# Transposing the gated output of a Mamba-2 layer with a DMA in place of TensorE

### What is the reference?

```
xn   = layernorm(x)
proj = xn @ in_proj_w                    # gate, (x, B, C), dt
xBC  = silu(causal_conv4(proj[x, B, C]) + conv_bias)
dt   = softplus(dt + dt_bias);  A = -exp(A_log)
state_t = state_{t-1} * exp(dt_t * A) + dt_t * x_t * B_t
y_t     = state_t . C_t + x_t * D
yn  = y * rsqrt(mean(y*y over the 512 channels of a group) + eps) * norm_weight * silu(gate)
out = x + yn @ out_proj_w + ffn(xn)
```

### What was edited?

The eight transposes on TensorE and the VectorE copy are taken out. ScalarE issues one DMA transpose of all of `z16`, [128, 1024] in float16, straight into `zT16`. It stands after the first four decay exponentials of the next chunk and ahead of the last evictions of this one; the last of these exponentials now also waits for the split z and for the output matmuls two chunks back. TensorE waits for the DMA's semaphore (`zt_full`, 16 per transfer) ahead of the first output half, and the square on ScalarE that overwrites half of `z16` waits for the transfer too.

```diff
-        p_zT = p_x[:].bitcast(F16).rearrange("p (h i t) -> p h i t", h=2, i=XT)
...
@@ ScalarE, decay_exps
                 for h in range(4):
                     i = 4 * b + h
+                    if b == 0 and h == 3:
+                        at_least(act, z_split, k)
+                        at_least(act, out_done, 2 * (k - 1))
                     last = nc.scalar.activation(dec[:, i, :], p_dec[:, h * P:(h + 1) * P], ACT.Exp,
...
+            def gated_transposes(k):
+
+                if isinstance(k, int) and k == STEPS * 8 - 1:
+                    act.wait_ge(z_split, k + 1)
+                    at_least(act, out_done, 2 * k)
+                nc.scalar.dma_start_transpose(zT16[:].rearrange("p x i t -> p (x i) t"),
+                                              z16[:].rearrange("p x n -> p (x n)")).then_inc(zt_full, 16)
...
                         act.wait_ge(y_done, k + 1)
-                        at_least(act, ztr_done, k)
+                        at_least(act, zt_full, 16 * k)
...
                             decay_exps(k + 1, s if c < NC - 1 else 1 - s, (c + 1) % NC, 0)
+                        gated_transposes(k)
                         for q in units(3):
                             unit_out(v + 1, q, k)
...
@@ VectorE
-            def zt_out(k):
-
-                dve.wait_ge(ztr_done, k + 1)
-                at_least(dve, out_done, 2 * k)
-                nc.vector.tensor_copy(zT16[:], p_zT).then_inc(zt_evac, 1)
...
-                        if not first:
-                            zt_out(k - 1)
...
@@ TensorE
-            def gated_transposes(k):
-
-                pe.wait_ge(z_split, k + 1)
-                for x in range(2):
-                    for i in range(XT):
-                        last = nc.tensor.transpose(p_zT[:, x, i, :], z16[:, x, i * P:(i + 1) * P], ident16[:])
-                last.then_inc(ztr_done, 1)
...
-                        at_least(pe, zt_evac, k - 1)
+                        at_least(pe, xs_ready, k)
...
-                        if not first:
-                            pe.wait_ge(xs_ready, k + 1)
-                            gated_transposes(k - 1)
                         fill(1)
                         if not first:
-                            pe.wait_ge(zt_evac, k)
+                            pe.wait_ge(zt_full, 16 * k)
                             out_half(k - 1, 0, j if s == 0 and c == 1 else None)
...
-            gated_transposes(STEPS * 8 - 1)
-            pe.wait_ge(zt_evac, STEPS * 8)
+            pe.wait_ge(zt_full, 16 * STEPS * 8)
```

More of the change, by code:

```diff
@@ L561, in main_loop @@
         state_full, state_stored = sem("state_full"), sem("state_stored")
-        proj_done, xtr_done, misc_done, dec_done, inter_done, snew_done, intra_done, ztr_done, out_done = (
+        proj_done, xtr_done, misc_done, dec_done, inter_done, snew_done, intra_done, out_done = (
             sem(n) for n in ("proj_done", "xtr_done", "misc_done", "dec_done", "inter_done", "snew_done",
-                             "intra_done", "ztr_done", "out_done"))
+                             "intra_done", "out_done"))
         la_tr = sem("la_tr")
@@ L572, in main_loop @@
         la_ready, sg_ready = sem("la_ready"), sem("sg_ready")
-        cw_ready, halo_in, conv_step, conv_done, bc_split, dtx_done, dx_split, t_done, ydx_done, wx_split, g_done, g_split, st_scaled, st_done, st_split, y_done, z_done, var_done, z_split, zt_evac, acc_done = (
+        zt_full = sem("zt_full")
+        cw_ready, halo_in, conv_step, conv_done, bc_split, dtx_done, dx_split, t_done, ydx_done, wx_split, g_done, g_split, st_scaled, st_done, st_split, y_done, z_done, var_done, z_split, acc_done = (
             sem(n) for n in ("cw_ready", "halo_in", "conv_step", "conv_done", "bc_split", "dtx_done",
                              "dx_split", "t_done", "ydx_done", "wx_split", "g_done", "g_split", "st_scaled",
-                             "st_done", "st_split", "y_done", "z_done", "var_done", "z_split", "zt_evac", "acc_done"))
+                             "st_done", "st_split", "y_done", "z_done", "var_done", "z_split", "acc_done"))
         wx_done, skip_done, rstd_done, mhalf_ready = (sem(n) for n in ("wx_done", "skip_done", "rstd_done", "mhalf_ready"))
@@ L1044, in _ @@
             steps(dve, body)
-            zt_out(STEPS * 8 - 1)
             for b in range(2):
```

### What does the profiler show before the change?

One profiled execution on the slowest core, in us unless ns is written; L12 is line 12 of the kernel. 1 busy time (PEld: TensorE's weight loads), 2 busy tenths in 40 slices (PEclk: granted clock), 3 DMA queues, 4 the chain that ended last, 5 costly groups with the idle time before them and its releaser, 6 DMA issues.

```text
span 3358.6 us, 56267 instructions
## 1 busy us (share of the span) xinstructions
PE 3187.0 (95%) x19484; PEld 1582.4 (47%) x19484; DVE 2531.6 (75%) x4158; ACT 1901.1 (57%) x3481; POOL 341.2 (10%) x406
## 2 busy tenths in 40 slices
PE   6997999999999999999999899999999999999996
PEld 3553444444444444444444444444444444444443
DVE  5665687878788787878788687878788787878775
ACT  2102566656566565656666465656566565656663
POOL 0000001101011010101111001101011010101101
PEclk8998999999999999999999999999999999999997
DMA  4423111102010111101013211102010111102001
GB/s 154 163 70 137 48 49 49 49 25 68 31 45 31 50 49 50 49 32 61 31 70 107 99 49 50 49 25 68 31 45 31 50 49 50 49 26 67 31 7 54
DMA packets 55248, 188.96 MB, mean 56 GB/s; under 512 B 6400, under 2 KB 10624, under 8 KB 54272
## 3 DMA queue, kind: packets, MB, share of 16 engines
q1 hardware_dynamic: 54912, 184.72, 16.1%
HBM read 153.57 MB, written 31.13 MB: 55 GB/s over the span
## 4 chain that ended last, share of the span: by engine, by line
PE 53%; DVE 17%; issue 11%; ACT 8%; DVEq 1%; DMA 0%; ACTq 0%; POOL 0%; SPq 0%; POOLq 0%
PE m_ps L1054 49%; DVE m_conv L923 4%; DVE W_hl L888 3%; ACT m_dec L761 2%; ACT W_hl L710 2%; DVE m_dec L990 2%; DVE m_y L1023 1%; DVE m_dtx L978 1%; PE m_ps L1109 1%; DVE m_conv L919 1%; DVE m_xs L1029 1%; PE m_ps L1091 1%; ACT m_z L844 1%; DVE m_wx L993 1%; PE m_ps L1105 1%
## 5 line engine op out<-in xcount | busy, mean ns | idle before, releaser
L1054 PE MATMUL m_ps<-xn_hl,W_hl 128*128 128x512 f16 x4608 | 1053.4, 381 | 15.5 <-PEq L80 15.5
L1054 PE MATMUL m_ps<-W_hl,m_zT 128*128 128x512 f16 x3072 | 714.6, 383 | 17.3 <-DVE m_zT L941 15.1
L1054 PE MATMUL m_ps<-W_hl,xn_hl 128*128 128x512 f16 x3072 | 694.2, 379 | 0.0
L1054 PEld LDWEIGHTS m_ps<-xn_hl,W_hl 128*128 128x128 f16 x4608 | 440.1, 98 | 513.5 <-issue 26.1
L1054 PEld LDWEIGHTS m_ps<-W_hl,m_zT 128*128 128x128 f16 x3072 | 299.4, 99 | 393.2 <-DVE m_zT L941 24.3
L1054 PEld LDWEIGHTS m_ps<-W_hl,xn_hl 128*128 128x128 f16 x3072 | 292.8, 98 | 339.7
L923 DVE SCALAR_TENSOR_TENSOR m_conv<-m_raw,m_cwg,m_conv 128x512 f32<-128x512 f32 x576 | 433.0, 752 | 22.1
L949 DVE SCALAR_TENSOR_TENSOR m_acc<-m_ps,m_norms,m_acc 128x512 f32<-128x512 f32 x256 | 191.4, 748 | 249.0 <-PE m_ps L1054 248.8
L761 ACT ACTIVATE m_dec<-m_ps,m_rec 128x128 f32<-128x128 f32 x1024 | 291.0, 366 | 32.0 <-PE m_ps L1109 30.5
L842 ACT ACTIVATE m_z<-m_y 128x512 f16<-128x512 f32 x128 | 80.7, 630 | 345.1 <-DVE m_y L1023 345.1
L871 POOL TENSOR_TENSOR m_dtx<-m_dtx,m_rec 128x512 f32<-128x512 f32 x128 | 133.6, 1043 | 1108.7 <-DVE m_dx L981 1108.7
(11 more groups left out here) (140 smaller groups left out, 4092.2 us busy)
## 6 DMA issues: line engine op xcount, KB each, us to landing
stage_w<-in_w_proj SPq DMA_DIRECT2D x160, 512.0 KB, 3.6
stage_w<-in_w_out SPq DMA_DIRECT2D x64, 512.0 KB, 4.9
p_xrow<-in_x SPq DMA_DIRECT2D x16, 512.0 KB, 4.5
part_scratch<-p_orow SPq DMA_DIRECT2D x16, 512.0 KB, 2.9
m_acc<-part_scratch SPq DMA_DIRECT2D x4, 2048.0 KB, 9.1
out<-m_acc SPq DMA_DIRECT2D x4, 2048.0 KB, 6.7
stage_w<-in_w_base SPq DMA_DIRECT2D x8, 512.0 KB, 4.4
xn_scratch<-xn_hl SPq DMA_DIRECT2D x2, 2048.0 KB, 11.2
```

Of the source, the lines that this page charges most:

```text
L1054: last = nc.tensor.matmul(out, lhs(a), rhs(b), start=first and n == 0, stop=stop and n == 2)
```

### How fast was the old version?

| What | Value |
|---|---|
| Time, median of 3 | 3358.5 us (3355.14 to 3363.74) |
| Profiled execution, its span | 3358.6 us |
| TensorE matmul (PE) busy | 3187.0 us (95%), 19484 instructions |
| TensorE weight load (PEld) busy | 1582.4 us (47%) |
| VectorE (DVE) busy | 2531.6 us (75%) |
| ScalarE (ACT) busy | 1901.1 us (57%) |
| GpSimd (POOL) busy | 341.2 us (10%) |
| Chain that ended last | PE 53%, DVE 17%, issue 11%, ACT 8% |
| DMA | 188.96 MB, mean 56 GB/s, all issued from the sync engine's queue |

### Did it help?

The edit cost 2.8% of the run time.

The changed kernel takes 3449.18 us (median of 4 runs, 3446.37 to 3469.8) against 3359.07 us for the kernel before: ratio 1.0283, 95% interval 1.0255 to 1.0312. It is slower by 90 us, where 45 us faster was forecast; the range ended at 3440 us.

The account below looks back on a forecast made before the run. TensorE was taken to bound the main loop, busy for 3187.0 of 3358.6 us. From 3358.5 us, 95 us of gain came off and 50 us for ScalarE held by issuing was added: 3314 us, range 3262 to 3440.

Parts of the forecast that it names:

- cost side: The added DMA transpose per chunk on ScalarE's queue: 43 chunks at 1.2 us, 50 us added.
- ScalarE held by the issue: Issuing the transpose holds ScalarE 1 to 1.5 us before the eviction of B; about a third of 128 chunks pay, 50 us.
- gain side: TensorE transposes removed, 78 to 82 us, plus 15 us from VectorE's copy and waits: about 95 us less at best.
- The flight of the transpose: Issue to landing of the DMA transpose: estimated close to the 4.4 us available, so stalls in part of the chunks.
- the slack of 4.4 us: In the chunk shown, from the decay exponentials' end to the output matmuls' need: some 4.4 us for issue and landing.
- The other side that the prediction named: Issue holds ScalarE or flight overruns the slack by 2 us in 110 chunks: 220 us, about 3480 us; chance of slower 0.35.

### Why was the prediction wrong?

The main cause of the 90 us: the DMA transposes run beside other DMA traffic in two chunks of every eight, and the collisions stop TensorE. They cost 3.5 us in the chunk behind the loop's jump and 3.6 us in the fifth chunk of a step, 45 and 47 us over 13 of the 16 steps (without the first, the last and the one that reloads the accumulator). Taking the collisions away, with two waits on the sync engine and nothing else, brought the changed kernel from 3449 to 3315 us; the kernel before, with its loads held past the jump, also gained 35 us.

Two steps of the prediction failed. Its cost side knew one price of 50 us, for ScalarE held by the issue, and put nothing for what the transposes meet on the DMA engines; that price was about 100 us and the issue's 6.5 us. And its gain side took 95 us for work whose removal gave 26 us, some 9 of them an effect of the experiment.

**At the jump of the loop (45 us).** The prediction did not have this. The last transpose of a step, three weight loads of 512 KB and the instructions that the engines need after the jump are in flight together. In the kernel before, ScalarE stood there for 4.76 us in one such jump; with the transpose added it stood for 7.87 us and TensorE for 4.50 us. With the transposes issued but never awaited by TensorE, the kernel took 3391 us against 3334 us without them, and the chunk after the jump grew from 25.8 to 29.3 us. When the loads went out only after the transpose had landed, that chunk took 22.6 us and the kernel 3354 us. The kernel before gains from the same remedy: 3359 to 3325 us, with all the difference in that chunk. So weight loads in the way of instructions cost the kernel before about 2.8 us per step, and the transpose added another 3.5 us. That it is the instruction loads that wait is read from the DMA queues: in every jump of the kernel before and of the changed one ScalarE went on 1.7 to 2.7 us after the last packet of an instruction queue, however long the stall, and with the loads held five instruction packets are alone on the DMA engines and the stall is 2.48 us. No run moved an instruction load by itself.

The Trainium skill, "Runtime: NRT & Kernel Launch", section "Instruction fetch mechanics", says that a taken branch to a page that isn't resident forces a DMA fetch before execution goes on. The traces agree: ScalarE stood idle behind each of the 13 jumps, for 2.3 us at least.

**The flight of the transpose (47 us).** The prediction took the flight from issue to landing as close to the slack of 4.4 us in the chunk that it had looked at, and allowed 1 to 1.5 us of delay in a third of the chunks. Both the size and the pattern were off. In 82 of the 128 chunks the transpose lands in 3.0 to 3.1 us. Beside weight loads it takes 4.6 to 5.1 us in the third chunk of a step and 8.2 to 12.0 us in the fourth, in all steps but the last, and 5.6 to 11.6 us in the last chunk of 14 of the 16 steps. In the very chunk that the prediction had looked at, TensorE did not wait at all: the transpose was issued 6.1 us ahead of the output matmuls and landed after 4.9 us.

```profile
1778.03 1.30 ACTq L779 DMA_TRANSPOSE m_zT<-m_z  x1
...
1784.18 2.75 PE L1057 MATMUL m_ps<-W_hl,m_zT 128*128 128x512 f16 x12
...
m_zT<-m_z ACTq DMA_TRANSPOSE x1, 4.9
```

The chunk after it stalled, although it had some 8 us between issue and use (issued at 2395.22, wanted at 2403.29 us in one step). Its transpose and a state load with weight loads wait for the same split of z; it took 25.7 us in place of 22.1. Held apart, the transpose landed there in 3.1 us, and the time fell from 3354 to 3315 us. The transposes are 6.2% of the DMA engines' time on average, and this average said nothing of the two moments that counted.

The Trainium skill, "DMA: Bandwidth & Descriptors", section "Queues, rings and completion order", says that each DMA engine goes round-robin, packet by packet, between the queues that have work. The trace shows both queues served in the same 2 us: from 2401 to 2403 us the weight loads moved 0.30 MB in 85 packets with 51.4% of the engines' time, and the transpose 0.12 MB in 503 packets with 47.4%. The trace agrees that the engines' time is shared; it does not show that packets take turns, the two counts being so unequal. The Trainium skill, "Advanced Engine Details and Errata", section "X-Bar Transpose (TRN2)", has transposes as fast as regular DMAs. The traces agree nearly: 256 KB of transpose took 3.1 us alone, and the state load of 256 KB had a median of 2.8 us in the kernel before.

**What removal gains (26 us, not 95).** The prediction took TensorE's busy time in the transposes, 78 to 82 us, as time gained, because TensorE was busy for 95% of the span, and added 15 us for VectorE. With no transposing at all the kernel took 3334 us against 3360, so 26 us, and some 9 of these only because that kernel's last output matmuls need not wait for z. Two things were missing. In the first and second chunk of a step, which became no shorter, something else ends last: the stall behind the jump, and a wait of TensorE for `m_wx`, an operand of the state update that VectorE finishes late. And in the fourth chunk the time freed came back as a longer wait for that tile, 2.00 us in place of 1.56, after which the granted clock fell to 0.50 and twelve matmuls took 4.44 us in place of 2.75: the chunk grew from 24.4 to 25.8 us on average. The busy share of 95% was an average over chunks with different limits.

**ScalarE held by the issue.** The prediction took this as the likely price: 1 to 1.5 us, paid in full in a third of the chunks, 50 us, because TensorE already waited 30.0 us for the eviction of B that stands behind it. But 29.8 of these 30.0 us belong to 12 of the jumps, where ScalarE was stalled, and say nothing of the other chunks. The instruction does take 1.25 us in ScalarE's queue, but three exponentials run in that time, and the eviction behind them starts 0.3 us late (13.7 us in 46 waits and 9.0 us in 31). In the fourth chunk of a step TensorE waits 0.4 us for the eviction of B, 6.5 us in all. This term was too large.

**The other side that the prediction named** was that issue or flight would cost 2 us in most chunks, for 3480 us. The direction and nearly the size came out (3449 us), but by luck, since the route was another: the collisions cost two chunks in eight 3.5 to 3.6 us each, and the others 0.4 us at most.

**What the change is worth without collisions.** 3315 us against 3325 us for the kernel before with its loads held too. The two ratios to the kernel before, 0.9861 (0.984 to 0.9882) and 0.9884 (0.9864 to 0.9904), have overlapping intervals, so a gain of some 10 us is what the medians leave, and it isn't shown to be one. The chunks show why it is so little: over the 13 regular steps the other chunks together are 35 us shorter than in that kernel, and the fourth chunk of a step, with its wait for `m_wx` and the low clock behind it, is 27 us longer. Whether the fourth chunk's low clock can be avoided wasn't tried.

### What carries over to other kernels?

Before moving work to a DMA queue, list what else is released by the same event, and what the engines load just then. The loop's jump is such a moment here, since the queues q8 and q14 bring the instructions over the same DMA engines. A mean DMA share of a few per cent does not rule a collision out; look at the landing times chunk by chunk. And take a freed engine's time as gained only in the chunks where no other wait ends last, with the clock in view, since an engine that arrives earlier at a wait it cannot avoid may come out of it at the lower clock.

### What did the hardware show that was not expected?

- The same DMA transpose of 256 KB landed in 3.1 us alone and in up to 12.0 us beside weight loads of 512 KB.
- TensorE stopped for 4.50 us in the middle of twelve matmuls with all operands ready, at the jump of the loop, with no cause that the profile names. Keeping the other DMAs off that moment took nearly all of this wait away: 60.3 us in the changed kernel, 1.8 us with the loads held at the end of a step.
- After a wait of 2.00 us TensorE was granted the 1.2 GHz level (from 2502 to 2504 us in the kernel without transposing); after one of 1.56 us in the same chunk of the kernel before it kept 2.4 GHz. Of the 13 steps compared, 11 had the longer chunk without any transposing (26.1 us) and two the shorter (24.4), all after the same wait of 2.00 us, so the length of the wait alone doesn't decide it.
